# Rotary embedding by a row shuffle, gate and up as separate jobs, and new orders for the first sixteen steps

**Profiler page.** One profiled execution on the slowest core, in us unless ns is written; L12 is line 12 of the kernel. 1 busy time (PEld: TensorE's weight loads), 2 busy tenths in 40 slices (PEclk: granted clock), 3 DMA queues, 4 the chain that ended last, 5 costly groups with the idle time before them and its releaser, 6 DMA issues.

```text
span 411.0 us, 9536 instructions
## 1 busy us (share of the span) xinstructions
PE 378.3 (92%) x3980; PEld 322.9 (79%) x3980; DVE 237.0 (58%) x454; ACT 147.7 (36%) x255; POOL 208.5 (51%) x196
## 2 busy tenths in 40 slices
PE   4989978879785878999999999999999999999996
PEld 3868766657664766978888888888888888888886
DVE  0655347645763676684665646655557465564654
ACT  1313324245461333343433424343433343342321
POOL 2687436873573442336646635645563653653331
PEclk9999999988968899999999999999999999999999
DMA  8940101102111150003111202220210000000011
GB/s 255 347 114 0 54 5 29 42 18 78 29 30 51 29 180 1 2 0 79 30 48 51 79 26 51 53 53 26 67 63 1 2 1 2 0 2 0 2 38 66
DMA packets 10863, 20.57 MB, mean 50 GB/s; under 512 B 1338, under 2 KB 3140, under 8 KB 10692
## 3 DMA queue, kind: packets, MB, share of 16 engines
q1 hardware_dynamic: 10820, 19.96, 16.0%
HBM read 18.91 MB, written 1.05 MB: 49 GB/s over the span
## 4 chain that ended last, share of the span: by engine, by line
PE 88%; DVE 5%; issue 4%; ACT 1%; DMA 1%; POOL 0%; DVEq 0%; SPq 0%; POOLq 0%
PE bank L412 12%; PE bank L413 11%; PE bank L414 11%; PE bank L493 6%; PE scores L412 6%; PE scores L413 5%; PE scores L414 5%; PE bank L446 5%; PE bank L448 4%; PE bank L447 4%; PE scores L447 3%; PE scores L446 3%; PE scores L448 3%; PE scores L554 3%; PE scores L568 2%
## 5 line engine op out<-in xcount | busy, mean ns | idle before, releaser
L772 POOL TENSOR_TENSOR halves<-first,halves 128x512 fp32r<-128x512 f32 x63 | 82.1, 1304 | 128.2 <-ACT halves L700 111.1
L694 ACT ACTIVATE first<-first 128x512 f32<-128x512 f32 x64 | 40.5, 633 | 146.0 <-DVE first L924 146.0
L924 DVE TENSOR_SCALAR first<-bank,bias 128x512 f32<-128x512 f32 x40 | 30.0, 750 | 66.1 <-PE bank L414 66.1
L412 PE MATMUL bank<-xh,whi 128*128 128x512 f32 x160 | 65.1, 407 | 3.0 <-issue 3.0
L762 POOL TENSOR_TENSOR wlo<-raw,whi 128x512 fp32r<-128x512 f32 x48 | 61.8, 1291 | 8.0 <-ACT whi L679 8.0
L413 PE MATMUL bank<-xl,whi 128*128 128x512 f32 x160 | 63.7, 398 | 0.0
L414 PE MATMUL bank<-xh,wlo 128*128 128x512 f32 x160 | 63.3, 396 | 0.0
L700 ACT CAST halves<-first 128x512 fp32r<-128x512 f32 x64 | 39.6, 619 | 31.9 <-DVE first L937 23.8
L937 DVE SCALAR_TENSOR_TENSOR first<-first 128x512 f32<-128x512 f32 x64 | 46.9, 733 | 0.1
L446 PE MATMUL bank<-whi,halves 128*128 128x256 f32 x152 | 43.8, 288 | 2.1 <-DVE h L917 2.1
L447 PE MATMUL bank<-wlo,halves 128*128 128x256 f32 x152 | 43.4, 286 | 0.0
(11 more groups left out here) (142 smaller groups left out, 747.4 us busy)
## 6 DMA issues: line engine op xcount, KB each, us to landing
raw<-in_wffn SPq DMA_DIRECT2D x40, 256.0 KB, 2.7
raw<-in_x SPq DMA_DIRECT2D x8, 384.0 KB, 6.0
raw<-in_wffn SPq DMA_DIRECT2D x8, 260.0 KB, 2.7
raw<-in_wqkv SPq DMA_DIRECT2D x1, 1280.0 KB, 8.7
out<-h SPq DMA_DIRECT2D x8, 128.0 KB, 1.8
second<-in_wtok SPq DMA_DIRECT2D x2, 384.0 KB, 5.0
wo<-in_wo SPq DMA_DIRECT2D x1, 256.0 KB
pos<-in_pos SPq DMA_DIRECT2D x1, 128.0 KB, 5.9
```

What stands on the lines that cost most here:

```text
L412: nc.tensor.matmul(dst, wh, xhi, start=first, stop=False)
L694: nc.scalar.activation(swish[:, at % 2], gate[:, at % 2], ACT.Silu, scale=ALPHA)\
L772: nc.gpsimd.tensor_tensor(al[:, at % 4], act[:, at % 2], ah[:, at % 4].bitcast(F32), ALU.subtract).then_inc(al_ready, 1)
L924: nc.vector.tensor_scalar(gate[:, at % 2], gate_ps[buffer_of(at)], bias[e % 2][:, at % IC:at % IC + 1], LIMIT, ALU.add, ALU.min).then_inc( ...
```

**Old kernel.**

| what | before |
|---|---|
| median of 3 runs | 412.87 us |
| the profiled execution | 412.77 us, span 411.0 us |
| TensorE busy | 378.3 us (92%) |
| VectorE busy | 237.0 us (58%) |
| GpSimd busy | 208.5 us (51%) |
| ScalarE busy | 147.7 us (36%) |
| mean granted TensorE clock | 0.973 |
| chain that ended last | TensorE 88%, VectorE 5%, issue 4% |

**Reference program.**

```python
h = einsum('bnf,of->bno', patches(x), W) + b + pos_emb

q, k, v = split(einsum('btc,oc->bto', layernorm(h), w_in), 3)      # 16 heads of 16
# rotary: x*cos + x_sin*sin, x_sin = (-x[1], x[0], -x[3], x[2], ...) along the features of a head
att_num = exp(einsum('bhqd,bhkd->bhqk', rope(q), rope(k)) * scale)
att_den = sum(exp(einsum('bhqd,bhkd->bhqk', q, k) * scale), axis=-1, keepdims=True)
y = einsum('btc,oc->bto', einsum('bhqk,bhkd->bhqd', att_num / att_den, v), w_out)
h = h + layernorm(y + layernorm(h)) * gamma + beta

x = layernorm(h)
combine = softmax over the top 4 of (x @ router_weight.T + router_bias), 0 elsewhere
gate, up = split(einsum('nd,ejd->nej', x, gate_up_proj) + gate_up_proj_bias, 2)
act = (clip(up, -7, 7) + 1) * min(gate, 7) * sigmoid(1.702 * min(gate, 7))
h = h + einsum('ned,ne->nd', einsum('nei,edi->ned', act, down_proj) + down_proj_bias, combine)
```

**Patch.**

`qs` and `ks` are gone from all lists, and their columns from the weights (`QKV` is `3 * D`). VectorE exchanges the rows of q and k instead, with a shuffle out of the accumulation bank, and then multiplies by the cosine and by the sine. The gate and up products of a step become two jobs, `ga` and `up`, and the weights are laid out with all gate columns ahead of all up columns, so `ga` waits for the first half of the split pieces alone. A product that takes a bank of `scores` waits for `exped` of the scores before it, and `scores`, `mix` and `rT` wait for the banks that they write. The lists of all four engines are rewritten up to step 16; from there they are as before.

```diff
-QKV = 5 * D
+QKV = 3 * D
...
 def tensor_order():
...
+        ("x1T", 3), ("tok", 6), ("q", (0, 0)), ("v", 0), ("k", (0, 0)), ("q", (0, 1)), ("v", 1), ("k", (0, 1)),
+        ("v", 2), ("x1T", 4), ("tok", 7), ("x1T", 5), ("v", 3), ("scores", 0), ("v", 4), ("x1T", 6), ("x1T", 7),
+        ("mix", 0), ("rT", 0), ("proj", 0), ("scores", 1), ("q", (1, 0)), ("mix", 1), ("rT", 1), ("v", 5), ("proj", 1),
+        ("scores", 2), ("x2T", 0), ("k", (1, 0)), ("mix", 2), ("rT", 2), ("v", 6), ("q", (1, 1)), ("k", (1, 1)),
+        ("proj", 2), ("scores", 3), ("mix", 3), ("rT", 3), ("x2T", 1), ("proj", 3), ("scores", 4), ("x2T", 2),
+        ("v", 7), ("mix", 4), ("rT", 4), ("x2T", 3), ("proj", 4), ("logits", 0), ("scores", 5), ("lgT", 0), ("ga", 0),
+        ("up", 0), ("ga", 1), ("up", 1), ("mix", 5), ("rT", 5), ("ga", 2), ("x2T", 4), ("proj", 5), ("up", 2),
+        ("scores", 6), ("ga", 3), ("up", 3), ("mix", 6), ("rT", 6), ("ga", 4), ("proj", 6), ("x2T", 5), ("up", 4),
+        ("scores", 7), ("dn", (0, 0)), ("dn", (0, 1)), ("mix", 7), ("rT", 7), ("dn", (0, 2)), ("proj", 7), ("x2T", 6),
...
                 if place[job] >= RING:
-                    pe.wait_ge(y_ready, mixes(job))
+                    pe.wait_ge(exped, count_before("scores", job))
+                    pe.wait_ge(y_ready, count_before("mix", job))
...
-            def gate_up(p):
+            def gate_up(p, src):
                 m = p % IC
                 e, half = unit_of(p)
-                split_weights(p, GU_PIECES)
...
+                split_weights(p, (src + 1) * DK)
...
                 elif kind == "mix":
                     pe.wait_ge(exped, at + 1)
                     taken(pe, ("v", at))
+                    quiet(job, 4)
...
-                elif kind in ("qs", "ks"):
+                elif kind in ("q", "k"):
                     half, c = at
-                    taken(pool, (kind[0], at))
-                    taken(pool, (kind, at))
-                    b = "qk".index(kind[0])
-                    if kind == "qs":
+                    pool.wait_ge(turned, turns.index((kind, at)) + 1)
+                    b = "qk".index(kind)
+                    if kind == "q":
...
-                    dst = (ropes if kind[1:] else ropec)[:, "qk".index(kind[0])]
-                    nc.vector.tensor_tensor(dst.rearrange("p (b s) -> p b s", s=SEQ),
-                                            bank(job).rearrange("p (b s) -> p b s", s=SEQ),
-                                            table(C_SIN if kind[1:] else C_COS), ALU.mult).then_inc(freed(job), 1)
+                    by_image = [a.rearrange("p (b s) -> p b s", s=SEQ) for a in (ropec[:, b], ropes[:, b], bank(job))]
+                    links[0] += 1
+                    nc.vector.stream_shuffle(ropes[:, b], bank(job), [i ^ 1 for i in range(32)]).then_inc(chain, 1)
+                    nc.vector.tensor_tensor(by_image[0], by_image[2], table(C_COS), ALU.mult).then_inc(freed(job), 1)
+                    dve.wait_ge(chain, links[0])
+                    nc.vector.tensor_tensor(by_image[1], by_image[1], table(C_SIN), ALU.mult).then_inc(turned, 1)
```

More of the change, by code:

```diff
@@ L48, in chunk @@
     return [(kind, (half, c)) for kind in what]
-QKV_FIRST = [job for c in range(DK) for job in chunk(0, c, ("q", "qs", "k", "ks"))] + [("v", t) for t in range(TPH)]
+QKV_FIRST = [job for c in range(DK) for job in chunk(0, c, ("q", "k"))] + [("v", t) for t in range(TPH)]
 STEPS = EXPERTS * 2 * IC
@@ L63, in tensor_order @@
 def tensor_order():
[L64 to L81, removed]
@@ L82, in tensor_order @@
-    return order + [("dn", p) for p in range(STEPS - LAG, STEPS)]
-def vector_order():
[L86 to L109, removed]
@@ new lines, in tensor_order @@
+    order = [
+        ("tok", 0), ("tok", 1), ("tok", 2), ("x1T", 0), ("tok", 3), ("tok", 4), ("tok", 5), ("x1T", 1), ("x1T", 2),
+        ("x1T", 3), ("tok", 6), ("q", (0, 0)), ("v", 0), ("k", (0, 0)), ("q", (0, 1)), ("v", 1), ("k", (0, 1)),
[4 more added lines that the diff above has]
+        ("v", 7), ("mix", 4), ("rT", 4), ("x2T", 3), ("proj", 4), ("logits", 0), ("scores", 5), ("lgT", 0), ("ga", 0),
[9 rows of a table added]
+    ]
@@ new lines, in tensor_order @@
+    rest = [("dn", p) for p in range(WHOLE * IC, PREFIX - LAG)]
+    for p in range(PREFIX, STEPS):
+        rest += [("ga", p), ("up", p), ("dn", p - LAG)]
+    rest += [("dn", p) for p in range(STEPS - LAG, STEPS)]
+    return order + [job for job in rest if job not in order]
+def vector_order():
+    order = [
+        ("tok", 0), ("tok", 1), ("tok", 2), ("wsplit", 0), ("tok", 3), ("x1T", 0), ("tok", 4), ("wsplit", 1),
[8 rows of a table added]
+        ("u", 4), ("den", 7), ("take", (0, 0)), ("m", 4), ("mix", 7), ("proj", 7), ("take", (0, 1)), ("g", 5),
[4 rows of a table added]
+        ("m", 12), ("u", 13), ("take", (1, 3)), ("g", 14), ("downb", 0), ("downb", 1), ("take", (2, 0)),
+        ("take", (2, 1)), ("m", 13), ("u", 14), ("take", (2, 2)), ("g", 15), ("take", (2, 3)), ("m", 14), ("u", 15),
+        ("g", 16), ("downb", 2), ("m", 15), ("u", 16), ("downb", 3), ("m", 16),
+    ]
+    rest = []
+    for p in range(PREFIX, STEPS):
+        rest += (unit("take", p // IC - 1) if p % IC == LAG else []) + [("g", p), ("m", p - 1), ("u", p)]
+    rest += [("m", STEPS - 1), ("al", STEPS - 1)] + unit("take", STEPS // IC - 1)
+    return order + [job for job in rest if job not in order]
@@ L123, in scalar_order @@
 def scalar_order():
[L124 to L141, removed]
+    order = [
[5 rows of a table added]
+        ("scores", 4), ("v", 7), ("x2T", 2), ("split", (0, 4)), ("split", (0, 5)), ("rT", 4), ("split", (1, 0)),
+        ("x2T", 3), ("logits", 0), ("scores", 5), ("split", (1, 1)), ("split", (1, 2)), ("sil", 0), ("ah", 0),
+        ("rT", 5), ("sil", 1), ("split", (1, 3)), ("x2T", 4), ("sil", 2), ("scores", 6), ("ah", 1), ("sil", 3),
+        ("ah", 2), ("rT", 6), ("router", 0), ("x2T", 5), ("ah", 3), ("split", (1, 4)), ("sil", 4), ("scores", 7),
+        ("rT", 7), ("cTf", 0), ("sil", 5), ("ah", 4), ("x2T", 6), ("sil", 6), ("ah", 5), ("split", (1, 5)), ("x2T", 7),
+        ("ah", 6), ("sil", 7), ("sil", 8), ("ah", 7), ("logits", 1), ("sil", 9), ("ah", 8), ("sil", 10), ("ah", 9),
+        ("sil", 11), ("split", (2, 0)), ("ah", 10), ("router", 1), ("split", (2, 1)), ("sil", 12), ("ah", 11),
+        ("sil", 13), ("split", (2, 2)), ("split", (2, 3)), ("sil", 14), ("ah", 12), ("cTf", 1), ("ah", 13),
+        ("sil", 15), ("sil", 16), ("split", (2, 4)), ("ah", 14), ("split", (2, 5)), ("ah", 15), ("ah", 16),
+    ]
@@ L142, in scalar_order @@
+    rest = []
     for p in range(PREFIX, STEPS):
-        order += step(p) + split_after(p)
-    return order + [("ah", STEPS - 1)]
+        rest += [("sil", p), ("ah", p - 1)] + split_after(p)
+    rest += [("ah", STEPS - 1)]
+    return order + [job for job in rest if job not in order]
 def pool_order():
-    order = [("tok", t) for t in range(7)] + [("beta", 0), ("beta", 1)] + QKV_FIRST + [("beta", 2), ("beta", 3)]
-    order += [("tok", 7), ("proj", 0), ("norm2", 0), ("beta", 4)] + pieces(0, 0)
@@ L150, in pool_order @@
[L150 to L154, removed]
@@ L155, in pool_order @@
-    order += [("proj", 6), ("al", 3), ("norm2", 6)] + pieces(1, 4, 5) + [("proj", 7), ("norm2", 7)]
-    order += [("al", 4), ("al", 5), ("al", 6), ("al", 7), ("equal", 1), ("al", 8), ("al", 9), ("al", 10), ("al", 11)]
-    order += pieces(2, 0, 1, 2) + [("al", 12), ("al", 13)] + pieces(2, 3) + [("al", 14)] + pieces(2, 4, 5)
+    order = [
+        ("tok", 0), ("tok", 1), ("tok", 2), ("tok", 3), ("tok", 4), ("tok", 5), ("tok", 6), ("q", (0, 0)),
+        ("k", (0, 0)), ("beta", 0), ("q", (0, 1)), ("k", (0, 1)), ("tok", 7), ("beta", 1), ("beta", 2), ("proj", 0),
+        ("rw", 0), ("norm2", 0), ("beta", 3), ("proj", 1), ("q", (1, 0)), ("k", (1, 0)), ("norm2", 1), ("beta", 4),
+        ("split", (0, 0)), ("proj", 2), ("q", (1, 1)), ("split", (0, 1)), ("k", (1, 1)), ("norm2", 2), ("proj", 3),
+        ("norm2", 3), ("beta", 5), ("split", (0, 2)), ("split", (0, 3)), ("proj", 4), ("split", (0, 4)), ("norm2", 4),
+        ("split", (0, 5)), ("split", (1, 0)), ("al", 0), ("split", (1, 1)), ("equal", 0), ("split", (1, 2)),
[4 rows of a table added]
+        ("al", 16), ("split", (2, 4)), ("split", (2, 5)),
+    ]
@@ L158, in pool_order @@
+    rest = []
     for p in range(PREFIX, STEPS):
-        order += [("al", p - 1)] + split_after(p)
-    return order
-RELEASES = {"tok": 1, "x1T": 1, "q": 2, "qs": 1, "k": 2, "ks": 1, "v": 1, "proj": 1, "x2T": 1, "logits": 1,
+        rest += [("al", p - 1)] + split_after(p)
+    return order + [job for job in rest if job not in order]
+RELEASES = {"tok": 1, "x1T": 1, "q": 2, "k": 2, "v": 1, "proj": 1, "x2T": 1, "logits": 1,
             "lgT": 1, "cTf": 1, "downb": 1}
@@ L170, in build @@
     pe_order, dve_order, act_order, gp_order = tensor_order(), vector_order(), scalar_order(), pool_order()
-    sums = [s for s in gp_order if s[0] in ("qs", "ks")]
```

(86 more changed lines are left out.)

**Effect.** Change in run time: -4.3%.

The changed kernel takes 395.07 us (median of 4, 393.08 to 399.4) against 412.29 us; the ratio is 0.9567, 95% interval 0.951 to 0.9625. The ratio leaves out the run of 399.4 us, which fell in a slower state of the chip. Its profiled execution took 396.21 us with a span of 394.4 us. Of the span 16.6 us are gone: TensorE's busy time fell from 378.3 to 369.0 us (9.3), its idle time from 32.7 to 25.4 us (7.3). The mean granted clock did not rise, 0.968 after 0.973.

What follows compares the result with a forecast made beforehand. The prediction took TensorE to set the end, held earlier by its own work, attention tiles' round trips and a low clock. Its terms, 10.2 - 3 + 4 + 2 = 13 us, gave 399.5 us, 8 times in 10 between 391 and 407.

Steps and rivals of the forecast that it cites:

- Eight products, 10.2 us removed, four of them wholly on the path ahead of the first scores: TensorE: eight q and k products removed save 10.2 us, four in the dense stretch before the first scores, four in first tiles' rounds.
- VectorE's extra operation, charged at 3 us: VectorE: one more operation for each of eight q and k jobs adds 5.5 us, of which 3 us lengthen the kernel.
- The last k product goes earlier, 4 us: Second half's last k product moves ahead of the fourth tile's scores; its 6.2 us chain delayed the fifth's; 4 us credited.
- Gate on half of the weights and the new order of steps 0 to 15, 2 us: Gate products starting on half of the split weights, plus new orders of steps 0 to 15, gain 2 us.
- With fewer products TensorE idles and its clock falls, 415 us: Rival: TensorE idles, clock 0.66 spreads over 50 to 110 us, some 15 us lost, 415 us; slower by over 0.3%: 0.06.

**Why the prediction was right in its total and wrong in its sum.**

**The main cause is the new order of the jobs.** Of the 16.6 us between the traces before and after, 11.0 arise behind the fifth tile's scores, where no product was removed: there the change is one of job lists, of gate and up as separate jobs and of waits. The removed products pay only inside the new order. The four corners were measured, each as a ratio to the kernel before on the same chip ("old lists" are the job lists of the kernel before):

| | exchanged products on TensorE | shuffle on VectorE |
|---|---|---|
| old lists | 1 | 1.0182 (1.0144 to 1.0219) |
| new lists | 0.975 (0.97 to 0.98) | 0.9567 (0.951 to 0.9625) |

In the new lists the shuffle takes off 1.8% (7.6 us); in the old ones it adds 1.8% (7.5 us). The new lists take off 2.5% without the shuffle and 6.15% with it. Two things are not apart in these corners: the gate products that start on half of the split weights belong to the new lists, and the separate gate and up jobs and the waits on banks stand in all corners but the first.

The forecast was 399.5 us (391 to 407), the measurement 395.07 us: inside the range, and partly by luck. The sum of 13 us placed 11.2 of them ahead of the fifth tile's scores and 2 behind; the traces gained 5.6 ahead and 11.0 behind. Terms that were too high and too low cancelled:

- **"Eight products, 10.2 us removed, four of them wholly on the path ahead of the first scores": this step failed.** The price of a product was nearly right (successive matmuls of the dense stretch start 0.228 us apart, so eight products are 10.9 us; the 0.213 us of the forecast came from a count of records in a stretch of 10 us), its place on the path was not. TensorE was full ahead of the first scores, from 28.8 to 42.8 us, but beside it ran a second chain that ended with it: q and k through VectorE and on through GpSimd, which makes three operations of each q job. GpSimd's last sum before the change (start, length, engine, line, operation; in brackets the idle time before it) ended at 42.66 us, and the scores began at 42.91:

```profile
41.37 1.29 POOL L742 TENSOR_TENSOR kr<-ropec,ropes 128x512 f32<-128x512 f32 x1 [0.57 <-DVE ropes L830]
```

With four products gone the first scores began at 42.78 us in the old lists and at 42.01 us in the new ones. In the changed kernel the eight products computed twice cost 5.2 us, half their price; leaving them out in the old lists left 10.8 us more idle time and a lower clock.

- **"VectorE's extra operation, charged at 3 us": its place was wrong too, since it was charged as busy time.** The three operations of a job add up to 2.16 us where 2.07 was estimated, but a job stands in a chain with GpSimd and with one buffer for q's partial results, so the second q job waited for GpSimd's last read of the first. With the shuffle in the old lists this chain set the start of the first scores, and the kernel took 419.55 us. In the new lists no cost of it shows: with the shuffle and each product computed twice, and so as many matmuls as before, the kernel took 400.28 us (ratio 0.9692); with the exchanged products instead of the shuffle 403.04 us (0.975). So products and shuffle together gave 7.6 us in the new lists where 7.2 were forecast, out of two terms that were both too large.
- **"The last k product goes earlier, 4 us": right in its direction beside the shuffle.** With the shuffle and the new lists only up to the fifth tile's scores the kernel took 410.33 us, and 419.55 us with none of them: 0.025, about 10 us (9.2 by the medians). Those scores began at 83.15 us, where the old lists have 92.19. In the changed kernel the eighth token tile stands ahead of the first scores and not behind them, and GpSimd's last sum, for which TensorE had waited 2.4 us before, no longer stands in front of the fifth tile's scores; which of these moves counts was not tried apart. Without the shuffle the new lists reach these scores later than the kernel before, at 90.82 after 88.51 us, so this part of the order gains nothing by itself: it is what lets the removed products pay.
- **"Gate on half of the weights and the new order of steps 0 to 15, 2 us": mis-sized most of all.** With the shuffle and the new lists only from the fifth tile's scores on the kernel took 408.93 us, 10.6 us below 419.55 by the medians and 0.031, about 13 us, by the ratios. From the fifth to the eighth tile's scores 46.8 us passed before and 39.7 after. The trace of the kernel before shows the chain that held it (start, length, engine, line, operation; in brackets the idle time before it):

```profile
124.49 1.26 POOL L762 TENSOR_TENSOR wlo<-raw,whi 128x512 fp32r<-128x512 f32 x1
125.85 0.47 PE L412 MATMUL bank<-xh,whi 128*128 128x512 f32 x1 [2.98 <-issue]
...
133.66 0.74 DVE L929 TENSOR_SCALAR first<-bank,bias 128x512 f32<-128x512 f32 x1
134.70 0.42 DVE L817 TENSOR_TENSOR xl<-scores,xh 128x256 fp32r<-128x256 f32 x1 [0.29 <-ACT xh L636]
135.34 0.59 PE L545 MATMUL scores<-apart 2*128 2x256 bf16 x4 [3.82 <-issue]
```

GpSimd's split of the fourth weight piece holds step 4's products on TensorE, and with them the sixth and seventh tile's products behind; in VectorE's list the sixth tile's transposed rows (`xl`) stand behind that step's up product; the eighth tile's scores wait until `xl` has freed its bank. An expert's weights thus held up attention, though neither needs the other: the lists alone tied them. The same view of the changed kernel:

```profile
121.97 0.42 DVE L832 TENSOR_TENSOR xl<-scores,xh 128x256 fp32r<-128x256 f32 x1
122.32 0.74 DVE L941 TENSOR_SCALAR first<-bank,bias 128x512 f32<-128x512 f32 x1
122.61 0.59 PE L559 MATMUL scores<-apart 2*128 2x256 bf16 x4 [1.84 <-issue]
```

Now `xl` stands ahead of step 4's gate, and the wait is 1.84 us, where it was 3.82. The seventh tile's scores waited 3.5 us before, behind the router's logits on VectorE (`lg`), and 0.4 us after. I had seen these waits as idle time near 110 us and priced them as clock. How much of the gain is the earlier gate and how much the lists was not tried apart; with the old order behind the fifth tile's scores and the early gate the waits of 3.8 and 3.5 us were still there.

- **"With fewer products TensorE idles and its clock falls, 415 us": this is what the shuffle does in the old lists,** 419.55 us at a mean granted clock of 0.951 after 0.973. From 30 to 40 us TensorE was busy 7.20 us at full clock, and from 40 to 50 us it had 0.66 of it, that is partly the lower of its levels, 1.2 GHz. The Trainium skill ("TensorE: Matmul & The Clock Gate", Part 1) says that the gate follows how busy TensorE has been; the order of these rows agrees. In the traces busy time fell by 4.0 us where 10.9 us of matmuls were gone, so by this estimate the lower clock cost 6.9 us, the removed work came back whole as 10.8 us of idle time, and the span grew by 6.8 us. But work for TensorE does not mend it: with the products computed twice in those lists the clock was 0.950 in the trace, 0.950 to 0.962 in four runs, and the kernel took 423.81 us. So the missing products are not the main reason for the low clock; that the waits of the old lists are was not shown apart. What I missed is that the new lists remove enough of the waits: the changed kernel has a lower clock than before, 0.968, and is faster.

**What to carry to other kernels.**

Work taken off a full engine ahead of a join shortens the path only as far as the other chains into that join end earlier: measure those chains first. In kernels with hand-written job lists, look at each wait for a job that stands behind an unrelated one on a third engine; here the new order gave 10.3 us without the removal of 48 matmuls, and the removal only 7.6 us on top of it. And time an algorithmic change and a new order apart and together: here the one cost 1.8% without the other and gained 1.8% with it.

**What the runs showed of the hardware that was not expected.**

Some of VectorE's instructions with two operands in SBUF stretch to three times their length, while the statistics of the same tile, with one operand, kept theirs. The instructions around the tile `z` in the changed kernel (minimum, median, maximum in ns):

```profile
L802 DVE BATCH_NORM_STATS2 stat<-z x8: 426/427/428, 51.0 to 133.4; 128x6 f32<-128x256 f32 x8
L874 DVE SCALAR_TENSOR_TENSOR z<-z,mv,gamma x8: 474/476/1365, 51.8 to 134.2; 128x256 f32<-128x256 f32 x8
L879 DVE SCALAR_TENSOR_TENSOR h<-z,rstd,h x8: 475/587/1432, 52.7 to 135.7; 128x256 f32<-128x256 f32 x8
```

The 1.36 us one at 108.07 us lay beside this one of GpSimd:

```profile
107.88 1.27 POOL L777 TENSOR_TENSOR wlo<-raw,whi 128x512 fp32r<-128x512 f32 x1
```

The Trainium skill ("GPSIMD Engine Reference", Specifications) says that GpSimd shares its SBUF interfaces with VectorE, with contention where VectorE has two SBUF inputs; these rows agree. The two residual sums (`h<-z,rstd,h`) of 1.43 us, at 74.53 and 94.33 us, also lay beside GpSimd operations of 128x512. Where VectorE's instruction began first, at 67.71 us, it kept 0.48 us, and GpSimd's sum beside it took 1.46 us instead of some 1.27. The mean of the residual sum went from 541 ns before to 793 ns in the changed kernel; the new lists are not the reason, since it was 778 ns with the shuffle in the old ones.
